# A recommendation model on one core: one table's rows of six tiles fetched row by row by SyncE, and a loop over four tiles

## What was changed

In tiles 5, 7, 9, 11, 13 and 15, GpSimd leaves out the indirect DMA of the last table (table 25). SyncE fetches these rows instead, after its loads of weights. It writes the 6 x 128 row numbers to DRAM and reads them back into one partition. Then, for each of the six tiles, it loads 32 numbers at a time into registers and issues one DMA of 512 bytes for each row, 128 to a tile, into one of two places of a new buffer `spare`. From the third of these tiles on it waits until TensorE has turned the tile that used the same place before. TensorE waits for `spare`'s semaphore as well, and takes table 25 from there in those tiles. Two phases stand ahead of the loop now, and the loop has three turns of four phases each, since the place in `spare` and the counts of the last unit repeat every four tiles.

```diff
+BY_ROW = TABLES - 1
+FIRST_BY_ROW = 5
+TILES_BY_ROW = (NT - FIRST_BY_ROW + 1) // 2
+AT_ONCE = 32
...
-LOOPED = NT // 2 - 1
+STEP = 4
+LOOP_FROM = 4
+LOOPED = (NT - LOOP_FROM) // STEP
...
+        spare = sb("spare", [P, 2, D], F32)
+        row_list = sb("row_list", [1, TILES_BY_ROW * P], I32)
+        row_lists = nc.dram_tensor("row_lists", (TILES_BY_ROW, P), I32, kind="Internal").ap()
...
+            sp.wait_ge(rows_step, 8)
+            sp.dma_start(row_lists.rearrange("t p -> p t"), rows[:, FIRST_BY_ROW::2, BY_ROW],
+                         allow_slow_non_contiguous=True).then_inc(lists_out, 16)
+            sp.wait_ge(lists_out, 16)
+            sp.dma_start(row_list[:, :], row_lists.rearrange("(o t) p -> o (t p)", o=1)).then_inc(list_in, 16)
+            sp.wait_ge(list_in, 16)
+            numbers = [sp.alloc_register(f"row_number{n}") for n in range(AT_ONCE)]
+            for t in range(TILES_BY_ROW):
+                if t >= 2:
+
+                    sp.wait_ge(turns, (FIRST_BY_ROW + 2 * (t - 2)) * NU + NU)
+                for at in range(0, P, AT_ONCE):
+                    sp.load(numbers, row_list[0:1, t * P + at:t * P + at + AT_ONCE])
+                    for n, number in enumerate(numbers):
+                        row = sp.snap(number, min_val=0, max_val=TABLES * ROWS - 1)
+                        sp.dma_start(spare[at + n:at + n + 1, t % 2, :], table_rows[bass.ds(row, 1), :])\
+                          .then_inc(rows_by_sp[t % 2], 16)
...
                 for f in range(first, first + count):
+                    if f == BY_ROW and k in range(FIRST_BY_ROW, NT, 2):
+                        continue
                     nc.gpsimd.indirect_dma_start(
...
             phase(FIRST, Tile(1), Tile(0), first=True)
+            for n in range(2, LOOP_FROM):
+                phase(PHASE, Tile(n), Tile(n - 1))
             with pe.Fori(0, LOOPED) as t:
-                phase(PHASE, Tile(2, t), Tile(1, t))
-                phase(PHASE, Tile(3, t), Tile(2, t))
+                for n in range(LOOP_FROM, LOOP_FROM + STEP):
+                    phase(PHASE, Tile(n, t), Tile(n - 1, t))
```

In TensorE's `turn`:

```diff
-                pe.wait_ge(gathered[u], k.count(16 * UNITS[u][1], 16 * UNITS[u][1]))
-                for c in range(UNITS[u][1]):
-                    last = nc.tensor.transpose(turned[n % 2][:, c, :], ring[:, UNITS[u][0] + c, :], ident[:, :])
+                first, count = UNITS[u]
+                by_row = u == NU - 1 and k.half == 1 and k.number >= FIRST_BY_ROW
+                if u < NU - 1:
+                    pe.wait_ge(gathered[u], k.count(16 * count, 16 * count))
+                else:
+
+                    lacking = max(0, (k.number - FIRST_BY_ROW) // 2 + 1)
+                    pe.wait_ge(gathered[u], k.both(16 * (STEP * count - STEP // 2),
+                                                   16 * (count * (k.number + 1) - lacking)))
+                if by_row:
+                    pe.wait_ge(rows_by_sp[k.number // 2 % 2], k.both(16 * P, 16 * P))
+                for c in range(count):
+                    row_of = ring[:, first + c, :]
+                    if by_row and first + c == BY_ROW:
+                        row_of = spare[:, k.number // 2 % 2, :]
+                    last = nc.tensor.transpose(turned[n % 2][:, c, :], row_of, ident[:, :])
```

More of the change, by code:

```diff
@@ L106, in count, with both @@
     def count(self, each, plus):
-        return self.both(2 * each, each * self.number + plus)
-    def both(self, each_two, plus):
-        return plus if self.loop is None else self.loop * each_two + plus
+        return self.both(STEP * each, each * self.number + plus)
+    def both(self, each_loop, plus):
+        return plus if self.loop is None else self.loop * each_loop + plus
     def turned(self, n, plus=0):
-        return self.both(NU, NU * (self.number // 2) + n // 2 + plus)
+        return self.both(NU * STEP // 2, NU * (self.number // 2) + n // 2 + plus)
     @property
@@ L122, in pair @@
     def pair(self):
-        return self.number // 2 if self.loop is None else self.loop + self.number // 2
+        return self.both(STEP // 2, self.number // 2)
 def dlrm(nc, indices, tables, dense, bot_w0, bot_w1, bot_w2, top_w0, top_w1, columns, top_b1, top_w2, out):
@@ L201, in dlrm @@
         turns = sem("turns")
+        lists_out, list_in = sem("lists_out"), sem("list_in")
+        rows_by_sp = [sem(f"rows_by_sp{n}") for n in range(2)]
         act_kept, dve_kept = sem("act_kept"), sem("dve_kept")
@@ L622, in _ @@
             phase(FIRST, Tile(1), Tile(0), None, None)
+            for n in range(2, LOOP_FROM):
+                phase(PHASE, Tile(n), Tile(n - 1), Tile(n - 2), n - 2)
             with dve.Fori(0, LOOPED) as t:
-                phase(PHASE, Tile(2, t), Tile(1, t), Tile(0, t), t * 2)
-                phase(PHASE, Tile(3, t), Tile(2, t), Tile(1, t), t * 2 + 1)
+                for n in range(LOOP_FROM, LOOP_FROM + STEP):
+                    phase(PHASE, Tile(n, t), Tile(n - 1, t), Tile(n - 2, t), t * STEP + n - 2)
             phase(LAST, None, Tile(NT - 1), Tile(NT - 2), NT - 2)
```

## What the kernel has to compute

```python
x = relu(dense_x @ bot_w0.T + bot_b0)        # 13 -> 512
x = relu(x @ bot_w1.T + bot_b1)              # -> 256
x = relu(x @ bot_w2.T + bot_b2)              # -> 128
ly = vmap(lambda W, idx: W[idx])(emb_W, lS_i)             # 26 tables, 2048 samples
T = concatenate([x[:, None, :], transpose(ly, (1, 0, 2))], axis=1)
Z = einsum('bid,bjd->bij', T, T)
R = concatenate([x, Z[:, _LI, _LJ]], axis=1)              # 128 + 351
z = relu(R @ top_w0.T + top_b0)              # -> 1024
z = relu(z @ top_w1.T + top_b1)              # -> 1024
p = sigmoid(z @ top_w2.T + top_b2)           # -> 1
```

## Baseline

| | us |
|---|---|
| median of 3 runs (lowest, highest) | 570.94 (570.34, 572.05) |
| the profiled execution | 571.18 |
| its span in the trace | 569.4 |
| TensorE matmuls, busy | 523.2 (92%) |
| GpSimd, busy | 402.6 (71%) |
| VectorE, busy | 265.7 (47%) |
| ScalarE, busy | 229.1 (40%) |

### One profiled run, no edit

How to read it: one execution, slowest core, us unless ns; L and a number is a source line. 1 busy time by engine, 2 the same in 40 slices (tenths; PEclk the granted TensorE clock), 3 DMA queues, 4 the chain that set the end, 5 groups by cost and what they waited for, 6 DMA issues and landing times.

```text
span 569.4 us, 8684 instructions
## 1 busy us (share of the span) xinstructions
PE 523.2 (92%) x3192; PEld 443.2 (78%) x3192; DVE 265.7 (47%) x522; ACT 229.1 (40%) x504; POOL 402.6 (71%) x423
## 2 busy tenths in 40 slices
PE   1997789999999999999898999999898989989896
PEld 0785678888888889888787878788787869778785
DVE  3985764445353535344342535244343534344442
ACT  4464573524352535352432425343342425334241
POOL 6777777777777777777777777777777777777200
PEclk9998899999999999999998999999999999999999
DMA  7754743333333333333333333333333334333100
GB/s 175 221 154 87 187 94 52 54 54 51 56 50 52 54 51 53 52 52 53 52 55 51 51 53 53 54 53 51 53 53 52 52 53 52 53 52 55 24 1 1
DMA packets 16926, 36.67 MB, mean 64 GB/s; under 512 B 7792, under 2 KB 8048, under 8 KB 16912
## 3 DMA queue, kind: packets, MB, share of 16 engines
q0 software_dynamic: 13312, 27.29, 29.8%
q1 hardware_dynamic: 3504, 9.20, 5.5%
q10 hardware_dynamic: 96, 0.00, 0.0%
HBM read 36.46 MB, written 0.01 MB: 64 GB/s over the span
## 4 chain that ended last, share of the span: by engine, by line
PE 52%; POOL 27%; issue 10%; DMA 4%; DVE 3%; ACT 2%; SPq 1%; ACTq 0%; DVEq 0%
POOL ring L354 27%; PE banks L770 17%; PE banks L711 13%; PE banks L635 7%; PE banks L746 4%; PE turned L645 4%; PE banks L720 3%; DMA ring<-tables,rows 3%; PE banks L751 2%; PE banks L729 1%; DMA staged<-bot_w 1%; DVE h L563 1%; SPq L316 0%; DVE w_top L521 0%; ACT vecs L413 0%
## 5 line engine op out<-in xcount | busy, mean ns | idle before, releaser
L354 POOL DMA_INDIRECT ring<-tables,rows x416 | 401.5, 965 | 128.3 <-issue 123.4
L770 PE MATMUL banks<-w_top,z 128*128 128x512 f32 x768 | 196.7, 402 | 3.1 <-DVE w_top L521 1.6
L770 PEld LDWEIGHTS banks<-w_top,z 128*128 128x128 f32 x768 | 139.3, 189 | 33.4 <-ACT z L450 3.7
L711 PEld LDWEIGHTS banks<-vecs 128*123 128x123 f32 x1024 | 115.5, 191 | 5.1 <-issue 4.1
L711 PE MATMUL banks<-vecs 128*123 128x104 f32 x1024 | 117.3, 273 | 1.8 <-ACT vecs L413 1.3
L384 ACT ACTIVATE vecs<-turned 128x512 f32<-128x512 f32 (+1 forms) x56 | 56.5, 1010 | 114.1 <-PE turned L645 113.9
L588 DVE COPY dots<-banks 32x208 f32<-32x208 f32 (+1 forms) x128 | 67.6, 528 | 74.1 <-PE banks L711 72.9
L431 ACT ACTIVATE dots<-banks 32x208 f32<-32x208 f32 x128 | 67.9, 531 | 75.1 <-PE banks L711 74.3
L527 DVE COPY vecs<-turned 128x512 f32<-128x512 f32 (+1 forms) x56 | 56.0, 1001 | 53.6 <-PE turned L645 53.3
L645 PE MATMUL turned<-ident,ring 128*128 128x128 f32 x416 | 64.2, 276 | 16.7 <-DMA ring<-tables,rows 16.6
L645 PEld LDWEIGHTS turned<-ident,ring 128*128 128x128 f32 x416 | 49.4, 142 | 28.3 <-issue 12.4
(11 more groups left out here) (60 smaller groups left out, 357.3 us busy)
## 6 DMA issues: line engine op xcount, KB each, us to landing
ring<-tables,rows POOLq DMA_INDIRECT x416, 3.3
staged<-top_w SPq DMA_DIRECT2D x12, 512.0 KB, 4.2
staged<-dense SPq DMA_DIRECT2D x6, 128.0 KB, 4.8
staged<-bot_w SPq DMA_DIRECT2D x1, 512.0 KB, 6.6
b_rows<-top_b SPq DMA_DIRECT2D x1, 512.0 KB, 6.0
w_rows<-top_w SPq DMA_DIRECT2D x1, 512.0 KB, 6.9
staged<-bot_w SPq DMA_DIRECT2D x3, 64.0 KB, 2.2
rows<-indices SPq DMA_DIRECT2D x1, 182.0 KB, 2.6
```

What stands on the lines that cost most here:

```text
L354: nc.gpsimd.indirect_dma_start(out=ring[:, f, :], out_offset=None, in_=table_rows, in_offset=bass.IndirectOffsetOnAxis(ap=rows[:, k, f:f + ...
L711: last = nc.tensor.matmul(dot_banks[n][0:DOT_ROWS, g // 4, g % 4 * P:g % 4 * P + 4 * TABLES], group.rearrange("p q f -> p (q f)")[:, 0:DOT ...
L770: last = nc.tensor.matmul(C[:, c, :], z0[:, zs, k, :], w_top1[:, ws, k, outputs(c)], start=at == 0, stop=at == len(products) - 1)
```

## Forecast, written ahead of the run

GpSimd's gathers, 1.25 us each, were taken to set the pace in the kernel's second half. Six fewer save 7.5 us: 570.94 - 7.5 = 563.4 us, range 561 to 573 us.

## Measured

Change in run time: -1.3%.

The kernel after takes 563.47 us (563.34 to 566.0, 4 runs), the kernel before 570.66 us (570.34 to 572.05, 4 runs). The ratio is 0.9874, with a 95% interval of 0.9847 to 0.9901: 7.2 us faster.

A forecast was written before the change was run, and what follows sets the result against it.

The forecast's parts named there:

- The price of a gather: GpSimd's stream, second half: 32.5 us between tiles' last landings over 26 gathers, 1.25 us each, though one is busy 0.965 us.
- Where in the chain the six lie: All six gathers precede tile 15's last landing at 533.2 us; it comes 7.5 us earlier, what follows is unchanged.
- the sum: Whole kernel: six gathers at 1.25 us each, 7.5 us, taken from 570.94 us, giving 563.4 us.
- TensorE's slack: TensorE waits 16.6 us for rows; this covers the 7.5 us, 9 us stays, and gathers remain the pace.
- SyncE's budget: Six fetches from near 80 to 525 us, 74 us each, allow about 0.58 us a row; estimated 0.45 to 0.55 us.
- The margin that it called thin: SyncE's row fetches: estimated 0.45 to 0.55 us a row against about 0.58 us allowed, so just in time.
- The other side: The ways to a slower kernel, through SyncE's row cost or the longer loop and small DMAs; chance 0.22 for slower.
- strongest way to a slower kernel: SyncE needs over 0.58 us a row; at 0.7 us tile 15's rows land at 620 us, kernel ends near 657 us.
- The weaker way: Loop body of twice the size, or 768 small DMAs, costs TensorE or the gathers a few us each, eating the gain.

## Afterwards

### Why the prediction was right, and what it had mis-sized

**The cause of the gain, stated first.** GpSimd's stream of gathers set the end of the kernel, one gather every 1.25 us, and the change takes six of 416 out of it. The kernel before took 570.66 us beside the kernel after, and 570.46 us beside the experiments. With these six left out and nothing fetched in their place the kernel took 563.97 us, and with the full change 563.47 us. With eleven left out it took 557.38 us. With the new loop alone and all gathers back on GpSimd it took 571.79 us, a ratio of 1.0015 (0.9994 to 1.0037). So the gain comes from the number of gathers: 6.5 to 7.2 us for six, 13.1 us for eleven. SyncE's fetches cost nothing that shows at the pace that they have. The loop gives nothing; a cost of it up to 2 us is not excluded.

**The price of a gather.** The prediction took 32.5 us between the ends of two tiles over 26 gathers, 1.25 us each, and not the mean busy time of 0.965 us. Starts 1.25 us apart in the kernel after (0.94 us busy, 0.30 us between) agree with it. This price was right. At 0.965 us eleven gathers would have given 10.6 us, and they gave 13.1.

**Where in the chain the six lie.** It said that the last landing moves by 7.5 us and what follows keeps its length. The landing moved by 7.6 us, from 533.20 to 525.61 us, and the rest took 36.0 us where it had taken 36.2. The agreement inside this step is partly chance. The last gather was issued 8.5 us earlier, about 1 us more than six gathers give, and it then needed 3.30 us to land in place of 2.40. The prediction had neither term. The first is mostly a head start that has nothing to do with the change: the 80th gather already started 0.6 us earlier (110.16 in place of 110.78 us), long before the first one that is left out. With all gathers back on GpSimd and only the new loop left, the last gather was issued 1.2 us earlier than in the kernel before, with no gain in time.

The second is the term that was mis-sized: the sum gave all six gathers 1.25 us. With table 25 gone, tile 15 ends with table 24. That gather had landed at 532.95 us in the kernel before, 0.25 us ahead of table 25's, so by that row the last gather is worth 0.25 us and the sum, an estimate, is 5 x 1.25 + 0.25 = 6.5 us. In the kernel with the six left out and nothing fetched, which had no such head start (its 80th gather started at 110.90 us), the last landing came 6.9 us earlier than before. The times alone can't tell 6.5 from 7.5 us: the interval of the full change's ratio spans 5.6 to 8.7 us. The later landing isn't the work of SyncE's DMAs: it was there, at 3.33 us, in the kernel that fetches nothing in their place.

**TensorE's slack.** Of 16.6 us of waiting for rows it foresaw 9 us left; 11.8 us were left. TensorE's busy time was 3.1 us less after, 520.1 in place of 523.2 us, with the same 3192 matmuls, and 4.8 us less waiting plus 3.1 us less busy time make about the 7.8 us of the span. Where the 3.1 us come from is open. The granted clock from 24 to 60 us was 0.91 in the trace of before and 1.00 in that of after, but with eleven gathers left out it was 0.91 too and the busy time still 520.2 us. The use that the prediction made of the slack was right: there was more than the change could take, and with eleven gathers fewer 6.5 us of waiting for rows still remained.

**SyncE's budget.** It allowed 0.58 us for a row and estimated 0.45 to 0.55 us. The 376.2 us for 768 rows are 0.49 us for a row, and 74 us were allowed for a tile where the trace gives (525.8 - 86.6) / 6 = 73 us. That the estimate came out is in part luck, for its parts were others: it started from 0.35 to 0.42 us for the issue of a small DMA and added the address. In the trace the DMA of a row is busy for 0.225 us only and stands 0.43 us from the next with its address; the rest are the loads of 32 registers, 2.1 us each, four in a tile. The margin that it called thin was 10 us in each tile, and the last row was issued 63 us before TensorE needed it. The fetches began 6.6 us later than foreseen (86.6, not 80), since writing the row numbers to DRAM, in single numbers of four bytes, held SyncE for 11.5 us:

```profile
SPq L346 <- DMA row_lists<-rows: 11.5, 1, 11.5
```

**The other side.** The prediction's strongest way to a slower kernel was a SyncE that needs more than 0.58 us a row. It is real and didn't happen: with half as many DMAs again in SyncE's stream (83.4 us for a tile, 0.65 us for a row) the kernel took 627.98 us in a single run. (For 0.7 us a row its own terms, 620 and 36 us, add up to 656 and not 657 us.) The weaker way was that the small DMAs or the longer loop cost a few us each. Without the small DMAs the kernel took 563.97 us in place of 563.47, so they cost nothing that shows, and the longer loop cost 2 us at most.

The DMA engines themselves had room for both streams: their mean share from 100 to 500 us was 0.35 after, where it was 0.34 before. By the Trainium skill, "DMA: Bandwidth & Descriptors", section "Issuing engines are not separate DMA queues", DMAs of all engines end on the same 16 DMA engines, and starting them from several engines saves only sequencer time for issuing. The runs agree: six moved gathers gave 7.2 us, no more than the 6 x 1.25 us for which they had held GpSimd. The same page of the Trainium skill, section "SWDGE vs HWDGE vs iDMA", sends everything irregular to GpSimd. This kernel gets an irregular fetch out of plain DMAs of SyncE: with the row number in a register SyncE fetches 128 scattered rows in 62.7 us, fifty times GpSimd's 1.25 us, and that pays here because SyncE had nothing else to do and GpSimd's stream set the end.

### What to carry to other kernels

- Price an operation that you take out of an engine's stream by the distance between the starts of two of them, not by its busy time: here 1.25 us, not 0.965 us. Then look whether the engine that waits for it has waiting left to give up, and what becomes the last of the stream: by the trace the sixth gather was worth 0.25 us only, since the one ahead of it had landed hardly earlier.
- An idle engine can take a slow share of the work if its deadline is counted: first start, last need, units in between. Here six tiles had 73 us each and took 63 us; at 83 us each the kernel took 57.5 us more than the one before the change.
- When one gather more or less is the question, leave it out and fetch nothing, once with the number of the change and once with more. The slope tells whether the stream sets the time; here five gathers more gave 6.6 us more.

### What the runs showed of the hardware

- The time until a gather of 128 rows had landed went with the table. In ten tiles of the kernel before, table 24's gather took 3.3 to 3.5 us and table 25's, issued next, 2.4 to 2.8 us. Where table 24 ended tile 15 it took 3.30 to 3.38 us, with and without SyncE's DMAs. The order of the tables is the same in every tile, so it can be the table or its place in the order; the cause is open.
- On SyncE a DMA of one row of 512 bytes was 0.225 us busy and stood 0.43 us from the next with its address arithmetic. A DMA of 64 bytes from an address already in a register added 0.31 us (one run). Loading 32 registers from SBUF took 2.1 us.
- GpSimd's indirect DMAs of 128 rows of 512 bytes started 1.25 us apart, 0.94 us of it busy, for over 300 of them on end.
